# Own rows one round ahead, and the second layer's remainders in X, in a two-block graph network

**Trace summary.** The page is one execution under the profiler, slowest core; times in us unless marked ns, Lnnn a source line. Parts: engine busy times, 40 slices in busy tenths (PEclk is TensorE's granted clock), DMA queues, the critical chain, the costliest instruction groups (busy, mean ns, idle before and its releaser), DMA issues.

```text
span 3502.4 us, 53005 instructions
## 1 busy us (share of the span) xinstructions
PE 2942.2 (84%) x12103; PEld 1361.6 (39%) x12104; DVE 1095.9 (31%) x1880; ACT 503.0 (14%) x1046; POOL 2252.9 (64%) x2367
## 2 busy tenths in 40 slices
PE   7245677889999978899898898887998989889998
PEld 7112233334444434444343344333443434344444
DVE  8821112234444421112222233332222222222332
ACT  0500001111222210001111111111000101111122
POOL 1067777777777356666666677644676756677774
PEclk9689999999999999999999999999999999999999
DMA  5499999999999788888898999987898978889996
GB/s 181 176 333 318 319 323 341 360 368 377 383 385 383 269 310 307 304 296 314 285 332 311 344 359 378 347 290 278 303 315 287 326 255 300 299 302 319 335 334 234
DMA packets 276204, 1101.47 MB, mean 314 GB/s; under 512 B 51514, under 2 KB 53084, under 8 KB 276146
## 3 DMA queue, kind: packets, MB, share of 16 engines
q0 software_dynamic: 187680, 922.63, 73.7%
q10 hardware_dynamic: 64350, 136.70, 10.6%
q1 hardware_dynamic: 24148, 41.82, 3.4%
HBM read 1003.23 MB, written 98.54 MB: 315 GB/s over the span
## 4 chain that ended last, share of the span: by engine, by line
PE 55%; DMA 21%; issue 9%; POOL 7%; DVE 3%; ACTq 2%; ACT 2%; POOLq 0%; DVEq 0%; SPq 0%
PE sum_ps L1181 33%; PE prod_ps L1189 11%; POOL raw L456 7%; PE root_ps L1189 7%; DMA selfbuf<-rows 6%; DMA raw<-table,idx_ring 5%; DMA rows<-hbuf 3%; DMA table<-planes 3%; DMA selfbuf<-table 2%; PE selfT_ps L1203 2%; PE aggT_ps L1167 1%; DMA table<-stage 1%; PE sum_ps L1148 1%; DVE left_of L646 1%; ACTq L248 1%
## 5 line engine op out<-in xcount | busy, mean ns | idle before, releaser
L456 POOL DMA_INDIRECT raw<-table,idx_ring x2346 | 2243.4, 956 | 1126.8 <-issue 837.8
L1181 PE MATMUL sum_ps<-raw,oh 128*128 128x512 bf16 x7038 | 1611.9, 383 | 278.1 <-SPq L376 214.6
L1181 PEld LDWEIGHTS sum_ps<-raw,oh 128*128 128x128 bf16 x7038 | 663.6, 98 | 1136.6 <-issue 414.8
L769 DVE TENSOR_TENSOR oh<-iota_ps,dst_rel 128x1280 bf16<-128x1280 f32 x237 | 352.7, 1488 | 1069.7 <-PE sum_ps L1181 870.0
L1189 PE MATMUL prod_ps<-W,aggT 128*128 128x512 f32 x1176 | 533.9, 597 | 10.0 <-ACT aggT L891 9.2
L1189 PE MATMUL root_ps<-W,selfT 128*128 128x512 f32 x800 | 411.0, 662 | 124.1 <-ACT selfT L928 100.0
L891 ACT ACTIVATE aggT<-aggT_ps 128x512 f32<-128x512 f32 x147 | 87.8, 597 | 1813.3 <-PE aggT_ps L1167 1700.1
L1189 PEld LDWEIGHTS prod_ps<-W,aggT 128*128 128x128 f32 x1176 | 225.1, 192 | 246.0 <-issue 225.9
L1189 PEld LDWEIGHTS root_ps<-W,selfT 128*128 128x128 f32 x800 | 164.3, 212 | 322.0 <-issue 190.5
L1181 PE MATMUL sum_ps<-raw,oh_next 128*128 128x512 bf16 x882 | 217.3, 382 | 10.1 <-ACT agg L904 5.6
L928 ACT ACTIVATE selfT<-selfT_ps 128x512 f32<-128x512 f32 x100 | 59.7, 597 | 567.4 <-PE selfT_ps L1203 502.5
(11 more groups left out here) (150 smaller groups left out, 1205.5 us busy)
## 6 DMA issues: line engine op xcount, KB each, us to landing
raw<-table,idx_ring POOLq DMA_INDIRECT x2346, 5.2
table<-planes ACTq DMA_DIRECT2D x89, 384.0 KB, 5.8
selfbuf<-rows ACTq DMA_DIRECT2D x102, 256.0 KB
selfbuf<-table ACTq DMA_DIRECT2D x50, 384.0 KB
table<-stage SPq DMA_DIRECT2D x7, 2688.0 KB, 8.3
rows<-X ACTq DMA_DIRECT2D x49, 256.0 KB, 6.4
X<-rows ACTq DMA_DIRECT2D x49, 256.0 KB, 5.6
X<-in_x SPq DMA_DIRECT2D x6, 2048.0 KB
```

The source lines that it names most:

```text
L456: nc.gpsimd.indirect_dma_start(out=raw[:, n, j, :], out_offset=None, in_=tables[L][:, :], in_offset=bass.IndirectOffsetOnAxis(ap=idx_ring[ ...
L769: v.tensor_tensor(oh[:, which * HR:(which + 1) * HR, :, :].rearrange("p n j e -> p (n j) e"), iota_ps[:, 0:P].unsqueeze(1).to_broadcast([P ...
L1181: last = mm(bank, of[:, j, :], raw[:, n, j, p * D:(p + 1) * D], start=fresh, stop=False, skip_group_check=True)
```

**Starting point.**

- time, median of 3 runs: 3505.94 us (3505.06 to 3506.66)
- profiled execution: its time, its span: 3504.2 us, 3502.4 us
- mean granted clock of TensorE: 0.958 of full speed
- TensorE (PE) busy: 2942.2 us, 84%
- GpSimd (POOL) busy: 2252.9 us, 64%
- VectorE (DVE) busy: 1095.9 us, 31%
- ScalarE (ACT) busy: 503.0 us, 14%
- HBM read and written: 1003.23 MB and 98.54 MB, 315 GB/s over the span

**Reference program.**

```python
x = layernorm(x + gcn(x, src, dst, W, b) + t_emb @ Wt + bt)        # first layer
mean = lambda h: seg_sum(h[src], dst) / max(cnt, 1)
h = relu(mean(x) @ Wl1.T + x @ Wr1.T + b1)                          # second layer
y = mean(h) @ Wl2.T + h @ Wr2.T + b2                                # third layer
out = layernorm(x + y)
```

**Modification.** Own rows: the copy to `selfT` in round r and the load that follows it now belong to the round after (r + 1), so each layer starts with one more copy and load ahead of its loop, and the fp32 row tables get a third tile of zeros for the loads that run past the end. The table of rounds changes from a falling curve (about 1.7 rounds in each of the first half blocks, done after 58 of 78) to one round per half block, done after 50.

Remainders: in the second layer, outside of the last tiles, the fp32 remainder of the split is written to the tile of X and no longer over `hbuf`. VectorE's wait for the store of `hbuf` goes; ScalarE waits for the store of the tile before instead, when it writes `hbuf`. X's old rows are loaded back after the planes are stored, no longer right after the ReLU. The cast to the middle plane becomes a multiplication by 1.0.

```diff
-    ROOT_WINDOWS = 0.75 * NW
-    ROOTS_DONE = 34
+    ROOTS_DONE = 28
...
-        rows32 = [... [(T + 2) * P, D] ...]
+        rows32 = [... [(T + 3) * P, D] ...]
...
         def remainder(L, t1):
-            return raw[:, T - t1, 1, 0:2 * D].bitcast(fp32) if drained(L, t1) else hbuf[:, :]
+            if drained(L, t1):
+                return raw[:, T - t1, 1, 0:2 * D].bitcast(fp32)
+            return tile_of_x(t1) if L == 1 else hbuf[:, :]
...
-            link(v.tensor_scalar(rooted_w[:, 1:2], iota_s[:, 0:1], -1.0 / ROOT_WINDOWS, 1.0 - 1.0 / ROOT_WINDOWS,
-                                 ALU.mult, ALU.add))
-            link(v.tensor_scalar(rooted_w[:, 1:2], rooted_w[:, 1:2], 0.0, None, ALU.max))
-            link(v.tensor_tensor(rooted_w[:, 1:2], rooted_w[:, 1:2], rooted_w[:, 1:2], ALU.mult))
-            link(v.tensor_scalar(rooted_w[:, 1:2], rooted_w[:, 1:2], float(-T), float(T + 1), ALU.mult, ALU.add))
+            link(v.tensor_scalar(rooted_w[:, 1:2], iota_s[:, 0:1], 1.0, float(T + 1), ALU.add, ALU.min))
...
         def split(L, t1):
...
                 if L == 1:
                     dve.wait_ge(S["h_ready"], t1 + (DEV_LAG + 1))
-                    dve.wait_ge(S["h_stored"], t1 * 16 + (DEV_LAG + 1) * 16)
...
-                v.tensor_copy(plane(L, t1, 1), remainder(L, t1)).then_inc(S["split_step"], 1)
+                v.tensor_scalar(plane(L, t1, 1), remainder(L, t1), 1.0, None, ALU.mult).then_inc(S["split_step"], 1)
...
             def own_rows(L, r):                                   # ScalarE
-                act.wait_ge(S["selfT_done"], r + (T + 2) * (L - 1))
+                act.wait_ge(S["selfT_done"], r + ((T + 2) * (L - 1) + 1))
                 a.activation(selfT[:, :], selfT_ps[:, :], ACT.Copy).then_inc(S["selfT_ready"], 1)
-                act.dma_start(selfbuf[:, 0:D], rows32[L - 1][bass.ds(r * P, P), :]).then_inc(S["self_loaded"], 16)
+                act.dma_start(selfbuf[:, 0:D], rows32[L - 1][bass.ds(r * P + P, P), :]).then_inc(S["self_loaded"], 16)
...
         def high_plane(L, t1):
...
                 if not drained(L, t1):
                     act.wait_ge(S["planes_ready"], tile)
+                    act.wait_ge(S["h_stored"], t1 * 16 + DEV_LAG * 16)
                 a.activation(hidden(t1), tile_of_x(t1), ACT.Relu).then_inc(S["h_ready"], 1)
                 a.activation(plane(L, t1, 0), tile_of_x(t1), ACT.Relu).then_inc(S["high_ready"], 1)
                 act.wait_ge(S["h_ready"], t1 + (DEV_LAG + 1))
                 act.dma_start(rows32[1][bass.ds(t1 * P - P, P), :], hidden(t1)).then_inc(S["h_stored"], 16)
-                act.wait_ge(S["high_ready"], tile)
-
-                act.dma_start(tile_of_x(t1), rows32[0][bass.ds(t1 * P - P, P), :]).then_inc(S["x_reloaded"], 16)
+                if drained(L, t1):
+                    act.wait_ge(S["high_ready"], tile)
+                    reload(t1)
...
         def store_planes(L, t1):
...
+                if L == 1 and not drained(L, t1):
+                    reload(t1)
...
             for L in range(NL):                                   # ScalarE
...
                     act.dma_start(selfbuf[:, 0:D], rows32[L - 1][0:P, :]).then_inc(S["self_loaded"], 16)
+                    act.wait_ge(S["selfT_done"], (T + 2) * (L - 1) + 1)
+                    a.activation(selfT[:, :], selfT_ps[:, :], ACT.Copy).then_inc(S["selfT_ready"], 1)
+                    act.dma_start(selfbuf[:, 0:D], rows32[L - 1][P:2 * P, :]).then_inc(S["self_loaded"], 16)
...
             def own_rows(L, r):                                   # TensorE
                 pe.wait_ge(S["root_added"], r + (T * (L - 1) + FIN_LAG))
-                pe.wait_ge(S["selfT_ready"], r + (T + 1) * (L - 1))
+                pe.wait_ge(S["selfT_ready"], r + (T + 2) * (L - 1))
                 by_weights(root_ps[:, :], selfT, 1, S["root_ready"])
-                pe.wait_ge(S["self_loaded"], (r + (T + 1 + (T + 2) * (L - 1) + 1)) * 16)
+                pe.wait_ge(S["self_loaded"], (r + (T + 1 + (T + 3) * (L - 1) + 1)) * 16)
                 transpose_own()
```

More of the change, by code:

```diff
@@ L44, in gnn_resnorm @@
     assert STORE_LAG == FIN_LAG + 3 and ENDS == T - 4
-    ROOT_WINDOWS = 0.75 * NW
-    ROOTS_DONE = 34
-    assert ROOTS_DONE * SLOTS // HR > ROOT_WINDOWS + 2 * SLOTS // HR
+    ROOTS_DONE = 28
+    assert ROOTS_DONE * SLOTS // HR > T + 1 + 2 * SLOTS // HR
     NL = 3
@@ L71, in gnn_resnorm @@
         tables = [nc.dram_tensor(f"table{n}", [(T + (n == 0)) * P, PLANES * D], bf16, kind="Internal").ap() for n in range(NL)]
-        rows32 = [nc.dram_tensor(f"rows32_{n}", [(T + 2) * P, D], fp32, kind="Internal").ap() for n in range(1, NL)]
+        rows32 = [nc.dram_tensor(f"rows32_{n}", [(T + 3) * P, D], fp32, kind="Internal").ap() for n in range(1, NL)]
         X = sb("X", [P, T, D], fp32)
@@ L300, in _ @@
             sp.wait_ge(S["consts_made"], 1)
-            for rows, j in ((rows32[0], 0), (rows32[0], 1), (rows32[1], 0), (rows32[1], 1), (tables[0], 0)):
+            for rows, j in [(rows, j) for rows in rows32 for j in range(3)] + [(tables[0], 0)]:
                 to = rows[(T + j) * P:(T + j + 1) * P, :]
@@ L436, in _ @@
             pool.nop()
-            pool.wait_ge(S["zero_stored"], 16 * 5)
+            pool.wait_ge(S["zero_stored"], 16 * 7)
             for L in range(NL):
@@ L973, in store_planes, with reload @@
                               plane(L, t1, 0, PLANES)).then_inc(S["planes_stored"], 16)
+                if L == 1 and not drained(L, t1):
+                    reload(t1)
+            def reload(t1):
+                act.dma_start(tile_of_x(t1), rows32[0][bass.ds(t1 * P - P, P), :]).then_inc(S["x_reloaded"], 16)
             def store(t1):
@@ L988, in _ @@
                     act.wait_ge(S["h_stored"], 16 * (T + DEV_LAG + 1))
-                    act.wait_ge(S["selfT_done"], T + 2)
+                    act.wait_ge(S["self_loaded"], 16 * (T + 1 + T + 3))
                 if L == 0:
@@ L1063, in _ @@
             act.wait_ge(S["out_stored"], 16 * T)
-            act.wait_ge(S["self_loaded"], 16 * ((T + 1) + 2 * (T + 2)))
+            act.wait_ge(S["self_loaded"], 16 * ((T + 1) + 2 * (T + 3)))
         @block.tensor
@@ L1212, in _ @@
                     pe.wait_ge(S["wr_loaded"], 16 * L)
-                    pe.wait_ge(S["self_loaded"], (T + 1 + (T + 2) * (L - 1) + 1) * 16)
+                    pe.wait_ge(S["self_loaded"], (T + 1 + (T + 3) * (L - 1) + 1) * 16)
                     transpose_own()
```

**Effect.** New time over old: 0.9474, so faster.

| | before | after |
|---|---|---|
| time, median | 3506.3 us | 3322.16 us (3316.94 to 3327.68) |
| ratio of after to before | | 0.9474, 95% interval 0.946 to 0.9487 |
| span of the profiled execution | 3502.4 us | 3330.0 us |
| TensorE busy | 2942.2 us, 84% | 2897.0 us, 87% |

What follows compares the result with a forecast made beforehand. In the second and third layers TensorE was taken as close to the limit, idle about a tenth, with gathers at theirs in one of three stretches. 3506 - 200 + 80 = 3386 us; predicted 3385 us, range 3310 to 3460.

Steps and rivals of the forecast that it cites:

- The two TensorE waits of the own rows: Second and third layers: TensorE's waits for the selfT copy (100.0 us) and selfbuf load (60.3 us) should nearly go.
- The reason that I gave beside it: Own rows: copy and load are done one half block (about 15 us) ahead, since only one round falls into it.
- The rival, rounds that meet tile ends later in the layer: Later rounds meet tile ends, TensorE's load outruns the gathers' slack; about 20 us lost, 3526 us; slower had chance 0.06.
- The store of the hidden rows: The wait for hbuf's store goes; most is hidden behind TensorE's queue, 40 us of its 105 counted on the chain.
- The 80 us that the gathers and the later rounds would take back: Gathers must rise to about 340 GB/s and later rounds meet tile ends; together they take back 80 us.
- The limit under this term: Where the gathers already run at 369 GB/s, with DMA share 0.98, nothing more is to be had.
- TensorE's busy time, at which the sum put nothing: Second and third layers: the same matmul work stays, only packed denser; no gain in busy time was counted.

Runs made afterwards that it cites:

- the steeper table: Kernel before with ROOT_WINDOWS 0.5 * NW instead of 0.75 * NW, so rounds are done after 39 half blocks instead of 58; 3534.33 us, ratio 1.0068.

**Why the prediction was right, and where its steps were off.**

The main cause: TensorE no longer waits for ScalarE's copy and for the load of the own rows, because both are done one round ahead. That part alone, with everything else as before, took 3366.91 us instead of 3509.03, which is 142 of the 184 us of the whole change. In the second and third layers TensorE's idle time fell by 98 us, and its busy time, for the same matmuls, by 48, because the rounds no longer run at the lower clock after a wait (3 of 100 instead of 21). The remainders in X alone gave another 38 us (3470.5 us).

- **The two TensorE waits of the own rows, 160 us that should nearly go: right, 140 us went.** The wait for the copy of `selfT` fell from 100.0 us to nothing that the profile lists, that for the load of `selfbuf` from 60.3 to 19.8 us, the rest being the starts of the two layers. One round ahead and the new table together took 149 us off, and one round ahead alone 142.
- **The reason that I gave beside it, that only one round falls into a half block: wrong.** With the table of rounds alone changed, the kernel was 51 us slower (3559.68 us); with everything but the table, it took 3326.75 us, as fast as the whole change within the intervals. What counts is ScalarE's order: there the copy stands behind the previous half block's tile ends, and a round ahead it has a whole round of slack. With only that moved the wait for the copy fell from 100.0 to 6.2 us, although the rounds still came in pairs.
- **The rival, rounds that meet tile ends later in the layer: a loss, but only without the other part.** I gave it 3526 us for the whole change by way of the gathers. The table alone is 51 us slower, in part by way of ScalarE: TensorE stood 3.84 us in one round while ScalarE worked off a tile end's activations, and its waits for the copy rose from 100.0 to 124.9 us. One round ahead removes just that wait. Another part came with the table itself: TensorE's waits without a shown releaser rose from 13.8 to 35.4 us, and they stay in the whole change (47.1 us).
- **The store of the hidden rows, 40 us of its 105 on the chain: right.** The 40 was my judgement; no row gave it. Alone the part gave 38 us, all in the second layer (1158 to 1117 us; the third 1109 and 1114). In that layer the chain of waits put 9.6% (111 us) down to this store; with it gone, the time was 38 us shorter. TensorE itself had waited only 5.1 us in that layer for the copy of the transposed sums (`aggT`), which ScalarE makes and which that store held up.
- **The 80 us that the gathers and the later rounds would take back: about the size, for another reason.** The sum let 200 us of waits go (160 of the own rows, 40 of the store) and 80 come back, 120 in all; TensorE's idle time in the two layers fell by 119 us. The parts are not those that I had named, so this is luck in part: 140 us of the own rows' waits went and 40 us of its smaller ones, 28 us came back as waits for gathered rows (15.8 to 43.8 us) and 33 us as waits without a shown releaser before the rounds' products (13.8 to 47.1). The limit under this term was wrong too. I held that the gathers could give no more where they ran at 369 GB/s; in the like stretch near the end of the second layer they ran at 384 after the change, and TensorE worked 187 us of 200 instead of 179:

```profile
1940.00:2140.00 200.00, 186.79 (x778) 86.08 (x777) 72.27 (x124) 35.04 (x68) 152.06 (x158) 0.97 1.00 384
```

- **TensorE's busy time, at which the sum put nothing: the term that made 3385 too slow.** I took the same matmul work for the same time. It fell by 54 us (2013 to 1959). In the kernel before, a wait of 3.76 us was followed by eight products at a granted clock of 0.50, 6.77 us instead of 3.7; 21 rounds of 100 were so, 10 after the change. The own rows' products alone fell from 411.0 to 384.1 us in sum. Of the 63 us between 3385 and 3322, 54 are this term; the rest is about what the profiled execution lies above the median.

What stays open: how the other 27 of the 54 us are made up (matmul ends are modelled, and they overlap), what the waits without a shown releaser are, and why the gathered rows and the one-hot weights come late when the rounds are moved forward with the old code, which cost 26 us although fewer rounds met the lower clock.

**What to carry to other kernels.**

When a matmul waits for a small copy by an engine that also does long chains in program order, look where the copy stands in that engine's order, not how long it takes: moving it one turn ahead, with its load, gave 142 us here, while spreading the turns out without that cost 51. Price a TensorE wait with the slower products behind it: here 3.76 us of wait had 3.1 us more behind it. A share on the chain of waits is no forecast: the store that held 111 us of it in one layer was worth 38.

**What the runs showed of the hardware that I had not expected.**

With one round per half block, TensorE waits at the start of some early rounds for nothing that the profile shows, mostly some 50 us apart. From the timeline of after:

```profile
1325.03 5.39 PE L1195 MATMUL root_ps<-W,selfT 128*128 128x512 f32 x8 [3.23 <-issue]
```

Nine such waits of 3.0 to 3.4 us are in the kernel after (29 us in sum), eight in the run with table and one round ahead, and eight in the run with the table alone. In the five kernels with a falling table (before, one round ahead alone, the remainders alone, the steeper table, the whole change with the old table) no such wait is longer than 2.7 us. So they come with the new table. After seven of the nine the products took over 5 us: with the new table 10 rounds of the whole change ran at the lower clock, with the old table 3. What the engine waits for there no run shows. The Trainium skill (Runtime: NRT & Kernel Launch, Instruction fetch mechanics) says that a taken branch to code that has not been fetched stalls the engine until it is. The trace of after does not bear this out: its two instruction queues moved no packet from 1270 to 2255 us nor from 2323 us to the end, and eight of the nine waits lie there.
